# Global attention in a vision tower: short halves for the last unit of each image, value sums copied without zeros, final product in row halves in two banks

## What was changed

The last unit of an image has 576 real tokens; its halves become 288 tokens instead of 320, in the query projection, the energies, the exponentials and the value sums. One ScalarE copy now takes all 128 rows of bank 4 and puts the halves above each other, without zeros. The final product contracts over 64 rows in place of 128: products of the lower and of the upper row half alternate and write two banks, and `close` works on each bank in turn. The factor 1/8 moves from `close` to the value weights. The numbers in the model of the bank order are adapted.

```diff
+HFL = (NTOK - (UPB - 1) * UTOK) // 2
...
+        def half(i):
+            return HFL if i % UPB == UPB - 1 else HF
...
-        WRITES = {"E": 2, "M": 2, "L": 1, "Q": 1, "T": 1, "F": 1, "V": 0}
+        WRITES = {"E": 2, "M": 2, "L": 1, "Q": 1, "T": 1, "F": 2, "V": 0}
...
             def unnorm(i):
...
-                for hf in range(2):
-                    r = slice(64 * hf, 64 * hf + 64)
-                    a.activation(un[r, HF * hf:HF * hf + HF], bank[4][r, 0:HF], ACT.Copy).then_inc(S["sums_copied"], 1)
+                a.activation(un[:, 0:half(i)], bank[4][:, 0:half(i)], ACT.Copy).then_inc(S["sums_copied"], 1)
...
             def finish(i):
-                t.wait_ge(S["sums_copied"], 2 * i + 2)
-                bk_ = freed("F", i, 0)
-                for j in range(UT):
-                    l = t.matmul(bk_[:, 66 * j:66 * j + 66], un[:, 128 * j:128 * j + 128], wvx[:, :], start=True, stop=True)
-                l.then_inc(S["job_computed"], 1)
+                t.wait_ge(S["sums_copied"], i + 1)
+                upper, lower = (freed("F", i, 0, part) for part in range(2))
+                lo, hi = slice(0, 64), slice(64, 128)
+                n = half(i)
+                c3 = 384 - n
+                t.matmul(lower[:, 0:66], un[lo, 0:128], wvx[lo, :], start=True, stop=True)
+                t.matmul(upper[:, 0:66], un[hi, c3:c3 + 128], wvx[hi, :], start=True, stop=True)
+                t.matmul(lower[:, 66:132], un[lo, 128:256], wvx[lo, :], start=True, stop=True)
+                t.matmul(upper[:, 66:132], un[hi, c3 + 128:c3 + 256], wvx[hi, :], start=True, stop=True).then_inc(S["job_computed"], 1)
+                m = n - 256
+                t.matmul(lower[0:m, 132:198], un[lo, 256:n], wvx[lo, :], start=True, stop=True)
+                if m < 64:
+                    t.matmul(lower[m:64, 132:198], un[hi, 0:64 - m], wvx[hi, :], start=True, stop=True)
+                t.matmul(lower[hi, 132:198], un[hi, 64 - m:128 - m], wvx[hi, :], start=True, stop=True).then_inc(S["job_computed"], 1)
...
             def energies(i, k):
...
-                        l = t.matmul(bk_[:, 0:HF], xt[:, kt * 128:kt * 128 + 128], q[i % 3][:, HF * hf:HF * hf + HF], start=j == 0, stop=j == 1)
+                        l = t.matmul(bk_[:, 0:n], xt[:, kt * 128:kt * 128 + 128], q[i % 3][:, n * hf:n * hf + n], start=j == 0, stop=j == 1)
...
             def values(i, k):
...
-                    l = t.matmul(bank[4][64 * hf:64 * hf + 64, 0:HF], xv[:, kt, :], p32[s % NP][:, HF * hf:HF * hf + HF], start=k == 0, stop=k == TILES - 1)
+                    l = t.matmul(bank[4][64 * hf:64 * hf + 64, 0:half(i)], xv[:, kt, :], p32[s % NP][:, HF * hf:HF * hf + half(i)], start=k == 0, stop=k == TILES - 1)
...
-                v.wait_ge(S["band_ordered"], 3 * NW)
-                ch(v.memset(un, 0.0))
...
+            ch(v.memset(un[:, HF:], 1.0))
             v.memset(zm, 0.0).then_inc(S["window_phase_done"], 1)
...
             def close(i):
 
-                v.wait_ge(S["job_computed"], job_of["F", i, 0, 0] + 1)
-                pr = out_bank("F", i, 0)[:, 0:66 * UT].rearrange("p (t c) -> p t c", c=66)
                 a3_ = tk(att)
-                ch(v.reciprocal(rd.rearrange("p (t o) -> p t o", o=1), pr[:, :, 64:65]))
-                ch(v.tensor_scalar(rd, rd, float(C) ** -0.5, None, ALU.mult))
-                l = v.tensor_tensor(a3_, pr[:, :, 0:C], bc(rd.rearrange("p (t o) -> p t o", o=1), [128, UT, C]), ALU.mult)
-                l.then_inc(S["job_used"], 1)
-                v.wait_ge(S["job_used"], job_of["F", i, 0, 0] + 1)
+                rd3 = rd.rearrange("p (t o) -> p t o", o=1)
+                for part, tt, n in ((0, 3, 2), (1, 0, 3)):
+                    v.wait_ge(S["job_computed"], job_of["F", i, 0, part] + 1)
+                    pr = out_bank("F", i, 0, part)[:, 0:66 * n].rearrange("p (t c) -> p t c", c=66)
+                    ch(v.reciprocal(rd3[:, tt:tt + n, :], pr[:, :, 64:65]))
+                    v.tensor_tensor(a3_[:, tt:tt + n, :], pr[:, :, 0:C], bc(rd3[:, tt:tt + n, :], [128, n, C]), ALU.mult).then_inc(S["job_used"], 1)
+                v.wait_ge(S["job_used"], job_of["F", i, 0, 1] + 1)
```

More of the change, by code:

```diff
@@ L155, in vit_tower @@
         GROUPS = TILES // GROUP
-        un = cut(UTOK)
+        un = cut(HF + HF - HFL)
         p32 = [cut(UTOK) for _ in range(NP)]
@@ L354, in vit_tower @@
         global_work = global_order()
-        WRITES = {"E": 2, "M": 2, "L": 1, "Q": 1, "T": 1, "F": 1, "V": 0}
+        WRITES = {"E": 2, "M": 2, "L": 1, "Q": 1, "T": 1, "F": 2, "V": 0}
         STEP_NS = {"E": 136, "V": 270, "M": 222, "Q": 138, "T": 40, "F": 112, "L": 120}
-        LAST_NS = {"E": 136, "V": 270, "M": 4, "Q": 276, "T": 140, "F": 1005, "L": 100}
+        LAST_NS = {"E": 136, "V": 270, "M": 4, "Q": 276, "T": 140, "F": 560, "L": 100}
         DONE_NS = {"E": 300, "V": 432, "M": 386, "Q": 300, "T": 220, "F": 275, "L": 200}
@@ L383, in bank_order @@
                     if i >= 1:
-                        act = max(act, step_end[i - 1, TILES - 1] + 100) + 910
+                        act = max(act, step_end[i - 1, TILES - 1] + 100) + 455
                         sums[i - 1] = act + HANDOVER_NS
@@ L396, in bank_order @@
                         if (kind, i) == ("F", UNITS - 1):
-                            k = 5
+                            k = (5, 7)[part]
                         ready = max(wait, free[k])
-                    if kind == "M" and part == 1:
+                    if kind in ("M", "F") and part == 1:
                         pe = max(pe, ready)
@@ L426, in bank_order @@
                     else:
-                        dve, end = start + 1490, start + 930
+                        dve, end = start + (500, 1110)[part], start + (500, 580)[part]
                     free[k] = end + HANDOVER_NS
@@ L727, in q_high @@
                 a.wait_ge(S["job_computed"], job_of["Q", i, hf, 0] + 1)
-                a.activation(qh[i % 3][:, HF * hf:HF * hf + HF], out_bank("Q", i, hf)[:, 0:HF], ACT.Copy).then_inc(S["query_high"], 1)
+                n = half(i)
+                a.activation(qh[i % 3][:, n * hf:n * hf + n], out_bank("Q", i, hf)[:, 0:n], ACT.Copy).then_inc(S["query_high"], 1)
             def unnorm(i):
@@ L733, in unnorm @@
                 if i >= 1:
-                    a.wait_ge(S["job_computed"], job_of["F", i - 1, 0, 0] + 1)
-                for hf in range(2):
-                    r = slice(64 * hf, 64 * hf + 64)
-                    a.activation(un[r, HF * hf:HF * hf + HF], bank[4][r, 0:HF], ACT.Copy).then_inc(S["sums_copied"], 1)
+                    a.wait_ge(S["job_computed"], job_of["F", i - 1, 0, 1] + 1)
+                a.activation(un[:, 0:half(i)], bank[4][:, 0:half(i)], ACT.Copy).then_inc(S["sums_copied"], 1)
             def exponentials(i, k):
@@ L747, in exponentials @@
                     a.wait_ge(S["energies_ready"], 2 * g + hf + 1)
-                    a.activation(p32[g % NP][:, HF * hf:HF * hf + HF], out_bank("E", i, k, hf)[:, 0:HF], ACT.Exp, scale=sc[:, 1:2]).then_inc(S["exp_ready"], 1)
+                    a.activation(p32[g % NP][:, HF * hf:HF * hf + half(i)], out_bank("E", i, k, hf)[:, 0:half(i)], ACT.Exp, scale=sc[:, 1:2]).then_inc(S["exp_ready"], 1)
             for kind, i, n in global_work:
@@ L956, in q_proj @@
                 bk_ = freed("Q", i, hf)
-                c0 = i * UTOK + hf * HF
+                n = half(i)
+                c0 = i * UTOK + hf * n
                 for j in range(3):
-                    l = t.matmul(bk_[:, 0:HF], a3[:, j, :], xt[:, c0:c0 + HF], start=j == 0, stop=j == 2)
+                    l = t.matmul(bk_[:, 0:n], a3[:, j, :], xt[:, c0:c0 + n], start=j == 0, stop=j == 2)
                 l.then_inc(S["job_computed"], 1)
@@ L984, in max_rows @@
                 for c0 in (0, 128, 256):
-                    lo = hf * HF + c0
-                    n = min(128, HF - c0)
+                    lo = hf * half(i) + c0
+                    n = min(128, half(i) - c0)
                     while n > 0:
@@ L990, in max_rows @@
                         m = min(n, 128 - p0)
-                        l = t.matmul(bk_[r, lo - hf * HF:lo - hf * HF + m], zm[:, tt, 32:64], id16[:, p0:p0 + m], start=True, stop=True)
+                        at0 = lo - hf * half(i)
+                        l = t.matmul(bk_[r, at0:at0 + m], zm[:, tt, 32:64], id16[:, p0:p0 + m], start=True, stop=True)
                         lo += m
@@ L1017, in values @@
                 if k == 0 and i >= 1:
-                    t.wait_ge(S["sums_copied"], 2 * i)
+                    t.wait_ge(S["sums_copied"], i)
                 t.wait_ge(S["exp_ready"], 2 * s + 2)
                 for hf in range(2):
-                    l = t.matmul(bank[4][64 * hf:64 * hf + 64, 0:HF], xv[:, kt, :], p32[s % NP][:, HF * hf:HF * hf + HF], start=k == 0, stop=k == TILES - 1)
```

(13 more changed lines are left out.)

## What the kernel has to compute

```python
# x: (4, 64, 56, 56); after the window attention h is (4, 3136, 64)
def attn(x, Wq, Wk, Wv):                    # N = 3136 tokens, 64 channels
    q, k, v = x @ Wq.T, x @ Wk.T, x @ Wv.T
    energy = einsum('bqd,bkd->bqk', q, k)   # no scaling inside the softmax
    att = softmax(energy, axis=-1) * 64 ** -0.5
    return einsum('bqk,bkv->bqv', att, v)
h = h + attn(layernorm(h), Wq, Wk, Wv)
h = h + ffn(layernorm(h), ...)              # experts
```

## Baseline

| | |
|---|---|
| measured time, median of 3 | 1078.76 us (1076.36 to 1080.31) |
| the profiled execution | 1081.19 us, span 1079.4 us |
| busy over the span | PE 92%, DVE 70%, ACT 62%, POOL 18% |
| PE busy from 400 to 600 us | 198.92 us, granted clock 1.00 |
| DVE and ACT busy from 400 to 600 us | 142.21 and 128.60 us |
| exponential (L748), 128x320 | 551 ns one; five in a row 2.23 us |
| copies of the sums (L737), 64x320 | 432 ns one; the last unit's two: 0.89 us from 959.00 us |
| `close` of the last unit on DVE | 0.20, 0.17, 0.49 and 0.49 us from 961.31 us |

### One profiled run, no edit

The page is one execution under the profiler, slowest core; times in us unless marked ns, Lnnn a source line. Parts: engine busy times, 40 slices in busy tenths (PEclk is TensorE's granted clock), DMA queues, the critical chain, the costliest instruction groups (busy, mean ns, idle before and its releaser), DMA issues.

```text
span 1079.4 us, 24867 instructions
## 1 busy us (share of the span) xinstructions
PE 994.2 (92%) x9835; PEld 569.9 (53%) x9835; DVE 755.1 (70%) x1604; ACT 670.2 (62%) x1468; POOL 198.7 (18%) x266
## 2 busy tenths in 40 slices
PE   4589999659999999999999999999999999999992
PEld 3477777514555555555555555555555555565551
DVE  6489999885767766776677677767776676313774
ACT  3578888405665666566656665666566656744771
POOL 2245544400000000000000000000000000100785
PEclk9899999858999999999999999999999999988996
DMA  9630000000000000000000000000000000001233
GB/s 146 84 44 3 3 3 4 2 1 1 2 1 2 1 1 2 1 1 1 1 1 2 2 1 2 1 2 1 1 2 1 2 1 2 1 2 40 66 84 94
DMA packets 48410, 16.38 MB, mean 15 GB/s; under 512 B 43880, under 2 KB 48040, under 8 KB 48296
## 3 DMA queue, kind: packets, MB, share of 16 engines
q1 hardware_dynamic: 47872, 14.22, 8.2%
q10 hardware_dynamic: 424, 0.58, 0.2%
HBM read 11.51 MB, written 6.49 MB: 17 GB/s over the span
## 4 chain that ended last, share of the span: by engine, by line
PE 71%; DVE 10%; ACT 8%; issue 5%; SPq 2%; POOL 2%; DMA 1%; ACTq 0%; DVEq 0%; POOLq 0%
PE banks L1021 26%; PE bank L1010 19%; PE bank L970 5%; ACT scr L748 5%; PE banks L1010 3%; DVE scr L1277 3%; PE bank L1098 2%; DVE scr L1356 2%; PE bank L1000 2%; ACT scr L698 2%; PE bank L1087 1%; PE bank L884 1%; ACT scr L728 1%; PE banks L847 1%; PE banks L1087 1%
## 5 line engine op out<-in xcount | busy, mean ns | idle before, releaser
L748 ACT ACTIVATE scr<-bank,sc 128x320 f32<-128x320 f32 x861 | 387.6, 551 | 153.3 <-PE bank L1010 152.8
L1356 DVE TENSOR_REDUCE scr<-bank 128x1 f32<-128x512 f32 x513 | 321.7, 683 | 109.2 <-PE bank L970 93.0
L1021 PE MATMUL banks<-scr,xv 128*64 128x320 f32 x2000 | 316.4, 443 | 0.0
L1010 PE MATMUL bank<-scr,xt 128*128 128x320 f16 x1722 | 272.3, 301 | 1.7 <-DVE scr L1367 1.4
L1010 PEld LDWEIGHTS bank<-scr,xt 128*128 128x128 f16 x1722 | 160.2, 98 | 100.6 <-DVE scr L1356 18.4
L1021 PEld LDWEIGHTS banks<-scr,xv 128*64 128x64 f32 x2000 | 124.6, 136 | 124.0 <-ACT scr L748 32.8
L579 POOL TENSOR_TENSOR ln_s<-ln_s,nhalf 128x5 f32<-128x5 f32 x50 | 59.8, 1196 | 706.6 <-DVE ln_s L1149 624.6
L970 PE MATMUL bank<-xt,scr 64*128 64x512 f16 x513 | 95.4, 391 | 8.3 <-DVE scr L1356 5.3
L748 ACT ACTIVATE scr<-banks,sc 128x320 f32<-128x320 f32 x139 | 76.6, 551 | 20.1 <-PE banks L1010 20.1
L1277 DVE TENSOR_SCALAR scr<-scr,cs 128x320 f32<-128x320 f32 x160 | 72.1, 497 | 1.6 <-ACT scr L677 1.6
L1356 DVE TENSOR_REDUCE scr<-banks 128x1 f32<-128x512 f32 x87 | 59.4, 683 | 16.6 <-PE bank L970 16.5
(11 more groups left out here) (217 smaller groups left out, 1236.1 us busy)
## 6 DMA issues: line engine op xcount, KB each, us to landing
scr<-in_x SPq DMA_DIRECT2D x6, 756.0 KB, 8.8
tokens<-scr SPq DMA_DIRECT2D x20, 160.0 KB, 2.0
out<-tokens SPq DMA_DIRECT2D x52, 56.0 KB
scr<-in_experts SPq DMA_DIRECT2D x8, 129.0 KB, 2.1
scr<-in_x SPq DMA_DIRECT2D x2, 476.0 KB, 7.9
scr<-in_x SPq DMA_DIRECT2D x2, 280.0 KB, 6.1
cs<-in_cst ACTq DMA_DIRECT2D x1, 342.0 KB, 4.4
wt<-in_wts SPq DMA_DIRECT2D x1, 297.5 KB, 4.1
```

The source lines that it names most:

```text
L748: a.activation(p32[g % NP][:, HF * hf:HF * hf + HF], out_bank("E", i, k, hf)[:, 0:HF], ACT.Exp, scale=sc[:, 1:2]).then_inc(S["exp_ready"], 1)
L1010: l = t.matmul(bk_[:, 0:HF], xt[:, kt * 128:kt * 128 + 128], q[i % 3][:, HF * hf:HF * hf + HF], start=j == 0, stop=j == 1)
L1021: l = t.matmul(bank[4][64 * hf:64 * hf + 64, 0:HF], xv[:, kt, :], p32[s % NP][:, HF * hf:HF * hf + HF], start=k == 0, stop=k == TILES - 1)
L1356: v.tensor_reduce(mxk[i % 2][:, n // NKC, k:k + 1], out_bank("M", i, n, side)[:, 0:KC], AX.X, ALU.max).then_inc(S["job_used"], 1)
```

## On the chip

The edit saved 1.6% of the run time.

The kernel takes 1061.03 us (median of 4, 1060.52 to 1063.25) against 1078.68 us before (median of 4): a ratio of 0.9841, 95% interval 0.9818 to 0.9863, or 17.65 us less. The profiled execution took 1063.25 us.

The account below looks back on a forecast made before the run. The prediction took TensorE to bound the global attention. Gains of 10.8 us (columns), 0.3 (query projection), 9 (final product) and 0.8 (ends) sum to 20.9 us; less about 1 us for bank waits, this gave 1059 us, range 1054 to 1066.

Parts of the forecast that it names:

- Columns: Energies and value sums of the short units: 288 columns instead of 320 save 0.107 us a token step, 10.8 us in all.
- the query projection: Query projection with 288-token halves: a further gain of 0.3 us in all.
- The wait for banks in the short units: Short units: exponentials shrink by less than a tenth, so matmuls wait a little for their banks; about 1 us given back.
- A unit as the sum of its matmuls: Global attention: TensorE has no idle time to speak of, so a unit costs the sum of its matmuls.
- The final product: End of each unit: three pairs in opposite row halves replace five products of 1.26 us; 0.45 us off per unit, 9 us.
- The ends: After the last unit: one 0.44 us copy replaces two, VectorE loses 0.17 us scaling and half a wait; about 0.8 us.
- The strongest way to the other side: Rival: final-product pairs don't overlap (1.5 us, +5 us in all) and short units keep their old pace; about 1084 us.
- the moved clearing: The moved clearing of the sums buffer: worth a few tenths of a us either way.

## Looking back

### Why the prediction was right, and which terms were off

The forecast was 1059 us, range 1054 to 1066, faster; measured were 1061.03 us in place of 1078.68. The direction and the main mechanism held: fewer columns, and products that run in pairs, on an engine that sets the pace. Two things were off. The gain of the final product was put too high (9 us, measured 7.1), and the waits for banks too low (1 us, measured 1.6). Together that is 2.5 us, and the time was missed by 2.0. Part of the rest is a small gain that the forecast didn't have: with full halves put back, energies and maxima together still take 0.15 us an image less than before.

- **Main cause.** TensorE is the limit of the global attention (in the kernel before it was busy 198.92 of the 200 us from 400 to 600 us, at a granted clock of 1.00), and the change takes work off it in two places of about equal size. The time of an image, five units, fell from 180.07 to 175.80 us: 4.27 us, and 17.1 of the 17.65 us in four images. With full halves of 320 tokens put back alone in the last unit of each image the kernel took 1069.08 us and an image 177.90: the short halves are 2.10 us of the 4.27. With all products of the final product reading the same 64 rows, and nothing else changed, it took 1069.48 us and an image 177.91: the overlap of opposite row halves is 2.11 us.
- **Columns (288 in place of 320 in the energies and value sums), forecast 0.107 us a step and 10.8 us in all.** Right: the energies of a group fell from 2.82 to 2.55 us, and two value steps from 1.23 to 1.13. Added up from start to start and against the kernel with full halves, it is 2.65 us an image, 10.6 in all; the query projection adds 0.08 us an image, as forecast.
- **The wait for banks in the short units, forecast 1 us given back.** It is 1.6 us. Short halves should have made an image 2.65 us of columns and 0.08 us of query projection shorter, less 0.23 us for the longer final product (see below), which is 2.50; 2.10 were measured. The rest, 0.40 us, is in the row maxima, whose matmuls the change doesn't touch: 22.42 us an image in place of 22.02, of which 0.32 in three of the short unit's five groups (0.94, 0.94 and 1.34 us in place of 0.83, 0.83 and 1.25). TensorE's steps shrink by a tenth, while ten exponentials in a row still step at 0.38 us in place of 0.41. That the maxima wait for banks that ScalarE frees is shown by a run in which the exponentials of the short units covered only 256 columns: those three groups took 0.75, 0.75 and 1.02 us. An image got only 0.44 us shorter by it, since the energies then waited 0.25 us longer, for VectorE. The Trainium skill says under "PSUM Bottleneck" in "TensorEngine Tiling (Array Packing)" that tiling speeds up TensorE but not what empties PSUM. Here TensorE got faster by columns and not by tiling, and the maxima, 0.94 in place of 0.83 us, agree.
- **A unit as the sum of its matmuls, since TensorE has no idle time.** This premise was a little off. A busy share of 198.92 of 200 us still holds waits: the same six maxima matmuls take 0.83 us in the middle groups of a full unit, and 0.75 us in its first and last group, and in the short units with shorter exponentials 0.75 us everywhere. That the extra 0.08 us of a full unit is a wait for the same banks is the likely reading; exponentials of a full unit weren't shortened in any run.
- **The final product, forecast 0.45 us off each of 20 units, 9 us.** It fell from 1.26 to 0.86 us, 0.40, in full units, but to 1.08 us only, 0.18, in the four short ones. The forecast took three equal pairs, 0.76 us, and a little more for the weight loads. The two large pairs did take a fifth of 1.26 us or less each (0.22 us from the first to the second). The last pair is of another form: weight loads that come 0.11 us apart are followed by a gap of 0.26 us (499.65 to 499.91 in the kernel after) where the array goes from 64 rows by 128 columns to 64 by 64. In a short unit the last tile takes three products, in forms 64 by 32 and 64 by 64, so one product and one change more. No run varied the form alone, so that the change makes the gap is read from the trace and not shown by an experiment. In all 0.40 x 16 + 0.18 x 4 = 7.1 us. The Trainium skill states in "TensorEngine Tiling (Array Packing)", section "Key Properties", that separate tiles of the array can load weights and multiply in parallel and that a change of the tiling mode drains TensorE; the pairs 0.01 us apart and the gap of 0.26 us agree with both.
- **The ends, forecast 0.8 us beside the final product.** From the last copy to the addition it was 3.27 us and is 2.26, 1.01 less, of which 0.18 is the product: about 0.8 as forecast. The forecast took the single copy as worth something at the end alone, and this step failed for the kernel as it is. With two copies put back alone, the energies at a unit's start took 2.95 in place of 2.82 us, the stage 3.0 us more, and the kernel 1062.74 us. Against the kernel before this isn't a gain, since its group took 2.84 us with two copies under a bank order made for them. That would mean that copy and bank order belong together, but two copies under the other order weren't run.
- **The strongest way to the other side**, pairs that don't overlap (1.5 us a product of six) and short units at the old pace, 1084 us, did not come: without the overlap an image would have taken 2.11 us more, as the run on the same rows shows, and the short units are faster by 2.10. That run also prices this way lower than the forecast did, at 1.29 us for the whole, as its last pair, which writes different output rows, still ran together.
- **Outside the stage** the profiled executions differ by up to about 4 us without any change there, with the clock: until the first final product 285.16 to 288.93 us, from the last addition to `h` to the end 112.81 to 117.13. The first moves in the order of the granted clock from 240 to 260 us, 0.83 down to 0.71. So the few tenths of the moved clearing can't be seen, and a forecast that is closer than some 2 us is luck in part.

### What to carry to other kernels

Where one engine has no idle time and the stage is periodic, read the price of a column or a matmul from the difference of two chain pieces, and check it by the period after; that gave 0.107 us a step here, and it held. Then ask for each shortened piece what its partner does: the exponentials shrank less than the matmuls, and about a seventh of the columns' gain (0.40 of 2.65 us an image) went into waits for banks. A busy engine can still wait: compare the same matmuls in different places, as here 0.75 and 0.94 us for six maxima matmuls of a short unit. The small products that were packed into halves of the array gained by overlap alone here (1.29 us on the same rows, 0.86 in opposite ones), so look at which of them can run together and count the changes of form among them. When one wait is taken away, look for the next one before counting it as a gain.

### What the runs showed of the hardware

A float32 product of 66 columns over 64 rows, next to another on the same rows, cost 0.22 to 0.27 us, hardly less than one over 128 rows (1.26 us for five, 0.25 each); two of them in opposite row halves took 0.22 us, as much as one. Two over 64 rows and 64 output rows each started 0.01 us apart on the same input rows, when their output rows differed.

The gap where the array's form changed within the final product was 0.26 us, 0.15 more than the usual 0.11 us step. The value steps, whose form differs from their neighbours', show the same 0.15 us: stretches of 4, 8 and 12 records took 0.69, 1.23 and 1.77 us from start to start, which is 0.135 us a record and 0.15 us once. No run varied the form alone.

Between the window stage and the global stage the granted clock is low: 0.62 from 200 to 240 us, where TensorE was busy 21.29 of 40 us, and 0.50, which is 1.2 GHz, from 240 to 250 us. After the last unit it is low again (0.79 in the first 20 us). The moment at which it is back at its upper level moved from run to run: with a mean of 0.83 to 0.71 from 240 to 260 us, the first final product started at 285.16 to 288.93 us.
